# A recurrent state turned by VectorE in blocks of 32, and another order of GpSimd's parts in the attention layer behind it

**Profiler page.** One profiled execution on the slowest core, in us unless ns is written; L12 is line 12 of the kernel. 1 busy time (PEld: TensorE's weight loads), 2 busy tenths in 40 slices (PEclk: granted clock), 3 DMA queues, 4 the chain that ended last, 5 costly groups with the idle time before them and its releaser, 6 DMA issues. The chain is left out here.

```text
span 3203.6 us, 117209 instructions
## 1 busy us (share of the span) xinstructions
PE 2771.4 (87%) x48924; PEld 1531.6 (48%) x48924; DVE 1949.0 (61%) x3754; ACT 1245.4 (39%) x1939; POOL 639.2 (20%) x736
## 2 busy tenths in 40 slices
PE   6999999998599999999999999848887788878873
PEld 2333333332588888888888888712222222222220
DVE  4555555557577767676767674467666566656660
ACT  1444445444011111111111111116666676656664
POOL 0000000000011212121212111242334333433332
PEclk8999999999799999999999999969998899889897
DMA  1211011101000000000000000023333433343332
GB/s 53 88 49 47 24 47 47 44 27 31 24 0 0 0 1 0 0 0 1 0 1 0 0 0 0 1 71 87 103 110 101 106 99 108 94 116 90 111 80 66
DMA packets 129544, 146.40 MB, mean 46 GB/s; under 512 B 23574, under 2 KB 89062, under 8 KB 129426
## 3 DMA queue, kind: packets, MB, share of 16 engines
q1 hardware_dynamic: 116754, 138.77, 15.9%
q10 hardware_dynamic: 12672, 6.29, 0.7%
HBM read 100.60 MB, written 44.40 MB: 45 GB/s over the span
## 5 line engine op out<-in xcount | busy, mean ns | idle before, releaser
L1368 DVE TENSOR_REDUCE x<-exp_ps 128x2 f32<-128x1024 f32 x352 | 427.1, 1222 | 260.1 <-PE exp_ps L1471 259.9
L834 PE MATMUL exp_ps<-region,gru_hT 128*16 128x128 f32 x16384 | 495.5, 273 | 0.4 <-DVE gru_hT L931 0.4
L834 PEld LDWEIGHTS exp_ps<-region,gru_hT 128*16 128x16 f32 x16384 | 431.5, 103 | 19.6 <-DVE gru_hT L931 1.1
L1314 ACT ACTIVATE region<-exp_ps,x 128x1024 f32<-128x1024 f32 x336 | 370.4, 1109 | 95.3 <-PE exp_ps L1446 95.3
L536 DVE TENSOR_REDUCE l_maxes<-exp_ps 128x2 f32<-128x1024 f32 x176 | 215.2, 1224 | 223.4 <-PE exp_ps L602 221.0
L869 ACT ACTIVATE gru_r<-exp_ps 128x128 f32<-128x128 f32 x256 | 71.1, 278 | 713.3 <-PE exp_ps L834 713.3
L767 POOL TENSOR_TENSOR xT<-xT,gru_hT 128x64 f32 (+1 forms) x256 | 135.9, 531 | 1000.4 <-DVE gru_hT L931 632.7
L896 DVE SCALAR_TENSOR_TENSOR xT<-x,condT,xT (+1 forms) x420 | 318.8, 803 | 1.1 <-issue 1.1
L820 PE MATMUL exp_ps<-region,gru_x_st 128*32 128x128 f32 x8192 | 294.2, 274 | 0.0
L1459 PE MATMUL bank<-region,x 128*17 128x512 f32 x2048 | 284.5, 629 | 8.7 <-ACT region L1314 5.3
L1471 PE MATMUL exp_ps<-region 52*128 52x512 f16 x704 | 144.2, 407 | 161.1 <-DMA region<-mask_bias_rows 129.5
(11 more groups left out here) (168 smaller groups left out, 3995.6 us busy)
## 6 DMA issues: line engine op xcount, KB each, us to landing
region<-key_query_scratch SPq DMA_DIRECT2D x128, 192.0 KB
l_rden<-rden_scratch SPq DMA_DIRECT2D x64, 256.0 KB
key_query_scratch<-x SPq DMA_DIRECT2D x48, 256.0 KB, 3.0
key_query_scratch<-region SPq DMA_DIRECT2D x48, 256.0 KB, 2.5
l_out<-x_scratch SPq DMA_DIRECT2D x64, 192.0 KB
l_xin<-in_x SPq DMA_DIRECT2D x16, 512.0 KB, 4.3
l_rden<-rden_scratch SPq DMA_DIRECT2D x128, 64.0 KB, 2.0
l_xres<-in_x SPq DMA_DIRECT2D x16, 512.0 KB, 3.6
```

The lines of the kernel that those rows point to most:

```text
L834: last = pe.matmul(out[QW * j:QW * j + rows, cols], hT[:, p, k, 0:rows], wh[:, k, j, gate, :], start=False, stop=True, skip_group_check=True)
L1314: act.activation(probs[:, 2 * (seg % 2) + hp, :, :], pairs[ring.place[2 * slot]][:, :, :], ACT.Exp, scale=factors[:, 2:3])\
L1368: dve.tensor_reduce(maxes[:, half, qt, head % HH:head % HH + 2], pairs[ring.place[2 * slot + 1]][:, :, :], AX_X, ALU.max).then_inc(taken[" ...
```

**Timings so far.**

| what | value |
|---|---|
| median of the runs | 3199.84 us |
| the profiled execution: its own time, and its span | 3205.41 us, 3203.6 us |
| mean granted TensorE clock | 0.943 |
| busy over the span: PE, DVE, ACT, POOL | 87%, 61%, 39%, 20% |
| recurrent stage, 1400 to 1600 us: PE, DVE, ACT, POOL busy, granted clock | 188.10, 141.58, 31.60, 40.79 us of 200, clock 1.00 |
| attention stage, 2600 to 2800 us: the same | 161.43, 125.10, 132.98, 74.44 us of 200, clock 0.88 |
| attention stage: first score matmul of two successive images | 2617.55 and 2682.18 us |

**Reference program.**

```python
def cell(h, x):                       # layer 2: 256 steps, h is 16 x 512
    gi = x @ W_ih + b_ih
    gh = h @ W_hh + b_hh
    i_r, i_z, i_n = jnp.split(gi, 3, axis=-1)
    h_r, h_z, h_n = jnp.split(gh, 3, axis=-1)
    r = sigmoid(i_r + h_r)
    z = sigmoid(i_z + h_z)
    n = tanh(i_n + r * h_n)
    h_new = (1.0 - z) * n + z * h
    return (h_new, h_new)
...
Q, K, V = (proj(Wq), proj(Wk), proj(Wv))          # layer 3, for each of 16 images
att = einsum('bhqd,bhkd->bhqk', Q, K) * (1.0 / sqrt(Dh)) + b[0]
att = softmax(att * m + (1.0 - m) * NEG_INF)
y = einsum('bhqk,bhkd->bhqd', att, V)

x = x + L0(x, cond); x = x + L1(x, cond); x = x + L2(cond, x); x = x + L3(x, cond)
```

**Patch.** In the recurrent stage unit 128 c + 32 j + f now stands in group j at column 32 c + f, where it was unit 128 j + f of group j. The weights keep their order in memory and the matmuls read a group's columns as four runs of 32. VectorE transposes the 32 x 32 blocks of the state straight into `hT`, which is 16 columns wider; the product takes its 16 or 32 columns from there. TensorE's turn, its PSUM bank and its semaphore are gone, and the six parts of the input product follow the recurrent product without a break. In the attention stage GpSimd finishes the third group of heads after both splits, and the queue loads that group's residual rows after the first half of the stack.

```diff
--- before.py
+++ after.py
@@ -130,8 +130,13 @@
 
 
     n = TC * TC * GATES * P
-    view = g.region[:, 0:4 * n].bitcast(F32).rearrange("p (w k j g f) -> p w k j g f", w=2, k=TC, j=TC, g=GATES)
+    view = g.region[:, 0:4 * n].bitcast(F32).rearrange("p (w k g n) -> p w k g n", w=2, k=TC, g=GATES)
     return view[:, 0], view[:, 1]
+
+
+def group_of(cols, j):
+
+    return cols.rearrange("p (c j f) -> p j c f", c=TC, j=TC)[:, j]
 
 
 def l3_raw_weights(g):
@@ -417,9 +422,7 @@
                 if n < 2 * TC * GATES:
                     which, k, slot = n // (TC * GATES), n // GATES % TC, n % GATES
                     w, dram, gate = gru_weights(g)[which], (g.l2_wi, g.l2_wh)[which], (0, 2, 1)[slot]
-                    act.dma_start(w[:, k, :, slot, :],
-                                  dram[k * P:k * P + P, gate * T:gate * T + T].rearrange("p (j f) -> p j f", f=P))\
-                       .then_inc(g.gru_w_loaded, 16)
+                    act.dma_start(w[:, k, slot, :], dram[k * P:k * P + P, gate * T:gate * T + T]).then_inc(g.gru_w_loaded, 16)
 
             def evac_sums(s, par, grp):
 
@@ -699,15 +702,16 @@
         sb = lambda name, shape, dt: ctx.enter_context(nc.sbuf_tensor(name, shape, dt))
         sem = lambda name: ctx.enter_context(nc.semaphore("gru_" + name))
         wi, wh = gru_weights(g)
-        bias = sb("gru_bias", [P, TC, 4, P], BF16)
+        bias = sb("gru_bias", [P, 4, T], BF16)
         ones = sb("gru_ones", [P, QW], BF16)
         x_st = sb("gru_x_st", [P, 2, TC, 2, B], F32)
-        hT = sb("gru_hT", [P, 2, TC, QW], F32)
+
+        hT = sb("gru_hT", [P, 2, TC, QW + HALF], F32)
         h_swap = sb("gru_h_swap", [P, P], F32)
         r_sb, z_sb, n_sb = sb("gru_r", [P, P], F32), sb("gru_z", [P, P], F32), sb("gru_n", [P, P], F32)
         m_sb, d_sb, e_sb, h_sb = (sb("gru_" + k, [P, P], F32) for k in ("m", "d", "e", "h"))
         r_ps, n_ps, z_ps = [g.bank[0], g.bank[1]], [g.bank[2], g.bank[3]], [g.bank[4], g.bank[5]]
-        t_ps, a_ps = g.bank[6], g.bank[7]
+        a_ps = g.bank[7]
 
         bias_loaded = sem("bias_loaded")
         setup, h0_loaded = sem("setup"), sem("h0_loaded")
@@ -718,7 +722,7 @@
         r_done, z_done, n_done = sem("r_done"), sem("z_done"), sem("n_done")
         m_done, a_done, d_done, e_done, h_done = (sem(k + "_done") for k in ("m", "a", "d", "e", "h"))
         copied = sem("copied")
-        swap_done, t_ready, hT_ready, added = sem("swap_done"), sem("t_ready"), sem("hT_ready"), sem("added")
+        swap_done, hT_ready, added = sem("swap_done"), sem("hT_ready"), sem("added")
         conv_done, max_done = sem("conv_done"), sem("max_done")
         block = ctx.enter_context(nc.Block())
         N = C
@@ -729,22 +733,21 @@
         def _(sp):
             sp.wait_ge(setup, 3)
             for j in range(TC):
-                sp.dma_start(h_swap[QW * j:QW * j + HALF, :], g.cond[:, j * P:j * P + P]).then_inc(h0_loaded, 16)
+                sp.dma_start(h_swap[QW * j:QW * j + HALF, :].rearrange("p (c f) -> p c f", c=TC), group_of(g.cond, j)).then_inc(h0_loaded, 16)
             for s, slots in enumerate((((0, 0), (1, 2), (3, 1)), ((0, 0), (2, 2), (3, 1)))):
                 for slot, gate in slots:
-                    sp.dma_start(bias[3 * s:3 * s + 3, :, slot, :],
-                                 g.bias_dram[GATES * s + gate].rearrange("t (j f) -> t j f", f=P)).then_inc(bias_loaded, 16)
+                    sp.dma_start(bias[3 * s:3 * s + 3, slot, :], g.bias_dram[GATES * s + gate]).then_inc(bias_loaded, 16)
             for n, w in enumerate((g.l3_wq, g.l3_wk, g.l3_wv)):
                 sp.dma_start(l3_raw_weights(g)[:, n], w.rearrange("(m p) c -> p m c", m=CC)).then_inc(g.l3_w_loaded, 16)
 
         @block.gpsimd
         def _(pool):
-            pool.memset(bias[:, :, :, :], 0.0).then_inc(setup, 1)
+            pool.memset(bias[:, :, :], 0.0).then_inc(setup, 1)
             pool.memset(h_swap[:, :], 0.0).then_inc(setup, 1)
             pool.memset(hT[:, :, :, :], 0.0).then_inc(setup, 1)
             pool.wait_ge(setup, 3)
 
-            pool.tensor_copy(hT[:, 0, :, 0:HALF], g.condT[:, :, :]).then_inc(hT0_ready, 1)
+            pool.tensor_copy(hT[:, 0, :, HALF:QW], g.condT[:, :, :]).then_inc(hT0_ready, 1)
 
             def stage(pair, par):
 
@@ -764,7 +767,7 @@
                     wait(pool, hT_ready, count)
                     t = pool.snap(pool.to_reg(count - 1))
                 dst = g.xT[:, :, :, bass.ds(t, 1)].rearrange("p k b o -> p k (b o)")
-                pool.tensor_tensor(dst, dst, hT[:, q, :, q * HALF:q * HALF + HALF], ALU.add).then_inc(added, 1)
+                pool.tensor_tensor(dst, dst, hT[:, q, :, HALF:QW], ALU.add).then_inc(added, 1)
 
             def pair_steps(pair, par, more=True, greatest=0):
                 if more:
@@ -814,11 +817,12 @@
                     wait(pe, done, 2 * (pair - 1))
                     for j in range(TC):
                         pe.matmul(out[QW * j:QW * j + QW, 0:(slots.stop - slots.start) * P], ones[:, :],
-                                  bias[:, j, slots, :], start=True, stop=True, skip_group_check=True)
+                                  bias[:, slots, :].rearrange("p g (c j f) -> p j g c f", c=TC, j=TC)[:, j],
+                                  start=True, stop=True, skip_group_check=True)
                 for k in ks:
                     for j in range(TC):
                         last = pe.matmul(out[QW * j:QW * j + QW, 0:P], x_st[:, par, k, :, :],
-                                         wi[:, k, j, gate, :], start=False, stop=True, skip_group_check=True)
+                                         group_of(wi[:, k, gate, :], j), start=False, stop=True, skip_group_check=True)
                 if gate == 2 and TC - 1 in ks:
                     last.then_inc(x_used, 1)
 
@@ -827,20 +831,14 @@
 
                 wait(pe, hT_ready, t)
                 rows = HALF if p == 0 else QW
+                state = slice(QW - rows, QW)
                 for out, cols, gate, done in ((r_ps[par], slice(0, P), 0, r_in), (n_ps[par], slice(P, 2 * P), 1, n_in),
                                               (z_ps[par], slice(0, P), 2, z_in)):
                     for k in range(TC):
                         for j in range(TC):
-                            last = pe.matmul(out[QW * j:QW * j + rows, cols], hT[:, p, k, 0:rows],
-                                             wh[:, k, j, gate, :], start=False, stop=True, skip_group_check=True)
+                            last = pe.matmul(out[QW * j:QW * j + rows, cols], hT[:, p, k, state],
+                                             group_of(wh[:, k, gate, :], j), start=False, stop=True, skip_group_check=True)
                     last.then_inc(done, 1)
-
-            def turn(t):
-
-                wait(pe, h_done, t + 1)
-
-                wait(pe, hT_ready, t)
-                pe.transpose(t_ps[:, 0:P], h_sb[:, :], g.ident[:, :]).then_inc(t_ready, 1)
 
             def step(pair, par, more):
 
@@ -848,10 +846,7 @@
                     t = 2 * pair + p
                     recur(t, p, par)
                     parts = [(pair + 1, 1 - par, (6 * p + i) // 4, ((6 * p + i) % 4,)) for i in range(6)] if more else []
-                    for part in parts[0:4]:
-                        feed(*part)
-                    turn(t)
-                    for part in parts[4:6]:
+                    for part in parts:
                         feed(*part)
 
             for gate in range(GATES):
@@ -921,15 +916,11 @@
                     wait(dve, z_done, t + 1)
                     dve.tensor_tensor(e_sb[:, :], d_sb[:, :], z_sb[:, :], ALU.mult).then_inc(e_done, 1)
                     wait(dve, e_done, t + 1)
-
-                    wait(dve, t_ready, t)
                     dve.tensor_tensor(h_sb[:, :], n_sb[:, :], e_sb[:, :], ALU.add).then_inc(h_done, 1)
+                    wait(dve, added, t - 1)
                     wait(dve, h_done, t + 1)
-                    wait(dve, t_ready, t + 1)
-
-                    wait(dve, added, t - 1)
-                    dve.tensor_copy(hT[:, 1 - p, :, (1 - p) * HALF:(1 - p) * HALF + HALF],
-                                    t_ps[:, 0:P].rearrange("f (j q b) -> f j q b", q=2, b=B)[:, :, p, :]).then_inc(hT_ready, 1)
+                    dve.transpose(hT[:, 1 - p, :, (1 - p) * HALF:(1 - p) * HALF + QW],
+                                  h_sb[:, :].rearrange("p (c f) -> p c f", f=QW)).then_inc(hT_ready, 1)
                     dve.stream_shuffle(h_swap[:, :], h_sb[:, :], SWAP).then_inc(swap_done, 1)
                     for n, m in taps[p]:
                         conv_tap(n, m)
@@ -1163,13 +1154,8 @@
                     wait(sp, stack_loaded[0], n(L, 2 * L))
                     wait(sp, stack_loaded[1], n(L, 2 * L))
                     store_parts(1, q_stored, n(2, 5))
-                if active(s, -1):
-                    load_x3(s - 1, 2, n(16, 0), n(128, -64))
-                    load_x3(s - 1, 3, n(16, 0), n(128, -64))
```

(11 more changed lines are left out.)

**Forecast.** The prediction saw time bound by the recurrent stage's serial chain of 256 steps and by TensorE's standstill before each attention image. From 3200 us it took 85 and 110, giving 3005 us, range 2950 to 3090.

**After the run.** Run time went down by 4.9%.

The changed kernel takes 3042.37 us (median of 4 runs, 3036.32 to 3045.86) against 3199.86 us (4 runs): 157.5 us less, ratio 0.9509 with a 95% interval of 0.9489 to 0.9529. The profiled execution has a span of 3041.0 us at a mean clock of 0.959.

The account below looks back on a forecast made before the run.

Parts of the forecast that it names:

- Recurrent stage, forecast 85 us: Recurrent stage: one VectorE instruction replaces the turn through TensorE and PSUM, saving 0.33 us in each of 256 steps, about 85 us.
- The turned state was forecast 0.34 us after the state: Recurrent step: VectorE's instruction priced at the shuffle's 0.30 us plus a few hundredths for the dependency, 0.34 in place of 0.70.
- the forecast's 0.33: Recurrent stage: us saved a step, from 0.36 with a small loss held likely, taken times 256.
- The input product ending about when the turned state arrives: Recurrent step: the next pair's input product parts run straight on, so TensorE does not eat up the saving; small loss likely.
- The way to a slower kernel that the forecast named: Recurrent matmuls: weights in runs of 32 cost a quarter more, 0.83 us a step, 212 us, about 3300 us; chance of slower 0.05.
- The key parts' split no longer behind a transfer: Attention stage, GpSimd: the split, behind a sum waiting 8.64 us for a transfer, can begin at about 2657, 11 us earlier.
- the standstill of 8.72 us gone: Attention stage: nearly all of TensorE's 8.72 us wait for the stack at the start of an image's slots should go.
- 8.5 us for each of 13 images, 110 us: Attention stage: gain taken from the removed standstill, 8.5 us for each of 13 full images, about 110 us.
- the late sums and the input copy behind them: Attention stage: the third and fourth sums come later and may hold up the next image's input copy; no size given.
- less of the slow clock: Attention stage: some of TensorE's slow clock after the standstill should go with it; no separate size given.

**Why the prediction had the direction right and the attention side too large.**

The forecast was 3005 us, between 2950 and 3090; measured are 3042.4. It foresaw 195 us of gain, 157.5 came. The main cause of the gain is that two waits on a serial path were cut: in the recurrent stage the way of the state through TensorE and PSUM, worth 84 us (with that part alone the kernel took 3116.8 against 3200.5 us), and in the attention stage TensorE's standstill of 8.7 us before an image's slots; that part is worth the other 74 us.

- Recurrent stage, forecast 85 us: measured 86 in the trace and 84 with that part alone. The term held, but not its pieces. The turned state was forecast 0.34 us after the state, by the shuffle's 0.30; it took 0.42 (0.31 us for the transpose, 0.11 us ahead of it). What made up for it: in the step with 16 rows for the product, 0.86 us lay before the change between the state's end and the next weight load, at 1502.73 and 1503.59, and not the 0.76 of the other kind of step, which the forecast had read. Both kinds of step now need 0.47, so they save 0.39 and 0.29 us, 0.34 in the mean. That this meets the forecast's 0.33 is in part luck: one error made up for the other.
- The input product ending about when the turned state arrives: right. The recurrent matmuls wait about 0.2 us a step (55.1 us over 256 steps ahead of that group).
- The way to a slower kernel that the forecast named, that weights in runs of 32 make the matmuls slower: it did not come. One took 274 ns in the mean after the change and 273 before.
- The key parts' split no longer behind a transfer, and the standstill of 8.72 us gone: right. It is 0.65 us.
- The step that failed is the size, 8.5 us for each of 13 images, 110 us. An image's period fell from 64.7 to 59.5 us (the input copies of the loop lie that far apart), 5.2 us, and the whole attention side gave 71 to 74 us. The forecast took the standstill's length for the gain. It named what would stand against it, the late sums and the input copy behind them, and then charged nothing for it; and it counted on less of the slow clock: TensorE waits about 4 us an image for that copy, and the first matmul groups after that wait run at a granted clock of 0.50 (1.2 GHz) for some 3.3 us, so its busy time in an image stayed at 51.3 us where 51.5 stood before. Of its idle time 5.1 us an image went.
- That wait is not what sets the new period. With the copy moved ahead of the sums TensorE's wait for it was gone and the kernel took 3050.2 us, no less than the 3042.4 of the changed kernel; VectorE waited 4.8 us an image for the denominators instead, and TensorE for VectorE. What the forecast did not see, by the chain of waits after the change, is that with the standstill gone a ring of transfers in SyncE's one queue comes back to the same transfer after 59.5 us, an image's period. No run shows this by shortening the ring. Loading the residual rows earlier, which should have freed sums and copy, made the maxima's store take 7.65 us in place of 3.47 and brought 5.0 us of standstill back: 3054.5 us. With the stack's second half loaded ahead of the last output stores the kernel took 3049.0 us, and with the early copy as well 3036.1, which is not clear of 3042.4: in both the late residual rows then took 8.6 to 9.9 us in place of 6.8 to 7.3. So what sets the 59.5 us stays in part open.
- GpSimd's order was only a part of the attention side's gain. With the queue's order left as it was the kernel took 3074.4 us: 42 us from GpSimd's order, 32 from the queue's.

**What to carry to other kernels.**

Where a standstill in a software pipeline is removed, ask which closed ring (a queue in program order, the engines between its transfers, and back) has the next longest period; the gain is the difference of the two periods (here 64.7 and 59.5 us), and not the length of the standstill (8.7 us). A wait that shows after the change is not yet the cause: here taking it away moved it to another engine and gained nothing. And an order that brings one transfer forward can make the next one longer: look at both in the trace. In a serial recurrence a saving per step multiplies cleanly, but read every kind of step, since one step's tail isn't the other's.

**What the runs showed of the hardware.**

- VectorE's transpose of 128x128 float32 in blocks of 32 took 0.31 us, the shuffle of as many values 0.29 to 0.30, but the instruction started 0.11 us after the one it depends on, where dependent sums of the same step start some 0.04 us after. It also waits for a second semaphore, and no run shows which of the two makes the gap.
- A small store of 24 KB took 3.5 us to land behind three stores of query parts, and 7.65 us with the residual rows ahead of it in the same queue. The residual rows of a group took 6.8 to 7.3 us, and 8.6 to 9.9 us where half a stack was issued right behind them.
- TensorE's granted clock over one image was 0.90 with one standstill of 8.7 us and 0.94 with one of 4.2; after the shorter one it was 0.50 (1.2 GHz) for some 3.3 us, and a group of eight matmuls took 1.72 us in place of 1.05.
